# Two group weighings and two pairs of additions leave the gaps of the next chunk's softmax for the stretch behind the last one

**Profiler page.** How to read it: one execution, slowest core, us unless ns; L and a number is a source line. 1 busy time by engine, 2 the same in 40 slices (tenths; PEclk the granted TensorE clock), 3 DMA queues, 4 the chain that set the end, 5 groups by cost and what they waited for, 6 DMA issues and landing times.

```text
span 6016.1 us, 81294 instructions
## 1 busy us (share of the span) xinstructions
PE 3609.7 (60%) x20528; PEld 3272.7 (54%) x20528; DVE 3587.4 (60%) x8191; ACT 2312.9 (38%) x5490; POOL 3134.0 (52%) x3142
## 2 busy tenths in 40 slices
PE   5888825555145557724666626566665666657666
PEld 3888824444145545514666625566654666546665
DVE  3865516666874443246666655566664666646666
ACT  3011104333143324434555403455544555445554
POOL 0277747777557770005666300666626666256662
PEclk9555557787577778866777658677776777767777
DMA  3233237666113330025555220555525554255553
GB/s 103 73 95 88 78 27 226 196 196 188 50 59 92 93 93 30 5 43 130 121 127 123 63 41 11 138 123 119 121 59 138 121 121 120 61 134 125 122 123 79
DMA packets 716749, 609.73 MB, mean 101 GB/s; under 512 B 471000, under 2 KB 611659, under 8 KB 715568
## 3 DMA queue, kind: packets, MB, share of 16 engines
q0 software_dynamic: 140800, 357.94, 22.0%
q1 hardware_dynamic: 575649, 248.42, 17.5%
HBM read 563.62 MB, written 42.34 MB: 101 GB/s over the span
## 4 chain that ended last, share of the span: by engine, by line
POOL 28%; PE 20%; issue 16%; DVE 14%; ACT 13%; DMA 6%; DVEq 1%; SPq 1%; ACTq 0%; POOLq 0%; PEldq 0%
POOL sb_rows L520 14%; POOL sorted_edges L485 7%; ACT sb_sel L1887 7%; PE bank_low L1946 7%; POOL sb_rows L1840 7%; DMA sb_rows<-row_table,sb_src_i 3%; ACT sb_sel L1890 3%; DVE sb_sums L2037 2%; PE bank_low L1240 2%; PE bank_high L1931 2%; PE bank_high L1511 1%; DVE sb_sums L873 1%; PE bank_low L1522 1%; PE bank_low L1025 1%; PE bank_high L1946 1%
## 5 line engine op out<-in xcount | busy, mean ns | idle before, releaser
L1840 POOL DMA_INDIRECT sb_rows<-row_table,sb_src_i x1760 | 1664.6, 946 | 1996.2 <-DMA dst_table<-sb_w 1047.2
L1946 PE MATMUL bank_low<-sb_sel,sb_rows 128*128 128x128 f32 x5280 | 976.1, 356 | 352.9 <-issue 338.1
L1946 PEld LDWEIGHTS bank_low<-sb_sel,sb_rows 128*128 128x128 f32 x5280 | 904.1, 264 | 361.6 <-issue 361.4
L2037 DVE TENSOR_TENSOR sb_sums<-sb_sums,bank_low 128x256 f32 x1320 | 554.0, 420 | 275.0 <-PE bank_low L1946 168.2
L520 POOL DMA_INDIRECT sb_rows<-v_table,sb_src_i x440 | 512.7, 1165 | 235.2 <-issue 129.8
L1931 PE MATMUL bank_high<-sb_sums 128*128 128x4 f32 x3520 | 465.1, 261 | 247.0 <-DMA sb_sums<-dst_table 192.3
L1931 PEld LDWEIGHTS bank_high<-sb_sums 128*128 128x128 f32 x3520 | 475.3, 214 | 250.0 <-issue 232.3
L520 POOL DMA_INDIRECT sb_rows<-k_table,sb_src_i x440 | 491.8, 1118 | 194.2 <-issue 134.0
L1887 ACT ACTIVATE sb_sel<-sb_w 128x128 f32<-128x128 f32 x1760 | 555.0, 385 | 0.0
L2025 DVE TENSOR_TENSOR sb_rows<-sb_rows,bank_low 128x1024 f32<-128x1024 f32 x440 | 527.0, 1212 | 6.5 <-DVE bank_low L2116 3.8
L1898 ACT ACTIVATE sb_sums<-sb_sums,sb_cols 128x512 f32<-128x512 bf16 x440 | 314.6, 715 | 527.2 <-PE bank_high L1931 276.2
(11 more groups left out here) (384 smaller groups left out, 7116.7 us busy)
## 6 DMA issues: line engine op xcount, KB each, us to landing
sb_sums<-q_table SPq DMA_DIRECT2D x440, 128.0 KB
sb_sums<-loc_rows SPq DMA_DIRECT2D x440, 128.0 KB
sb_rows<-in_dst_row SPq DMA_DIRECT2D x55, 512.0 KB, 3.8
sb_rows<-row_table,sb_src_i POOLq DMA_INDIRECT x1760
sb_sums<-dst_table SPq DMA_DIRECT2D x1760, 2.0 KB
sb_edge<-run_flags SPq DMA_DIRECT2D x288, 84.0 KB
sb_rows<-in_efT SPq DMA_DIRECT2D x55, 260.0 KB
row_table<-sb_h SPq DMA_DIRECT2D x4, 2843.8 KB
```

Source lines behind the costliest of these rows:

```text
L1840: pool.indirect_dma_start(out=m.rows[:, t % RING, :], out_offset=None, in_=m.row_table[:, :], in_offset=bass.IndirectOffsetOnAxis(ap=m.src ...
L1946: last = pe.matmul(f.products[q % 4][:, (2 * i + half) * P:(2 * i + half + 1) * P], m.rows[:, at, half * P:(half + 1) * P], m.sel[:, at, : ...
L2037: dve.tensor_tensor(w, w, bank, ALU.add).then_inc(f.on_added, 1)
```

**Old kernel.**

| what | value |
|---|---|
| median of the timed runs | 6020.49 us |
| the profiled execution | 6017.91 us, span 6016.1 us |
| busy: PE / DVE / ACT / POOL | 60% / 60% / 38% / 52% |
| chain of waits, by engine | POOL 28%, PE 20%, issue 16%, DVE 14%, ACT 13%, DMA 6% |
| row gathers of the four layers (L1840, POOL) | 1760, 1664.6 us busy, 946 ns each |
| additions (L2037, DVE) | 1320 in the group that the page shows, 420 ns each |
| weighings (L2025, DVE) | 440, 1212 ns each |
| granted TensorE clock, mean | 0.703 |

**Task.**

```python
def _gat_layer(x, src, dst, W, a_s, a_d, b, num_nodes):
    h = (x @ W).reshape(num_nodes, H, F)
    al_s = jnp.einsum('nhf,hf->nh', h, a_s)
    al_d = jnp.einsum('nhf,hf->nh', h, a_d)
    e = jax.nn.leaky_relu(al_s[src] + al_d[dst], 0.2)
    emax = jax.ops.segment_max(e, dst, num_segments=num_nodes)
    ee = jnp.exp(e - emax[dst])
    denom = jax.ops.segment_sum(ee, dst, num_segments=num_nodes)
    alpha = ee / (denom[dst] + 1e-16)
    out = jax.ops.segment_sum(alpha[:, :, None] * h[src], dst, num_segments=num_nodes)
    return out.reshape(num_nodes, H * F) + b
```

**Patch.** After a softmax, VectorE now weighs groups 4 and 5 too, behind the four that it weighed there before, with the additions of pairs 6 and 7 between them, as soon as it has loaded the node numbers of the chunk's second half (`late`) into registers. The gaps of the next softmax keep pairs 8 to 11, one in each of the first four, and the last two gaps are empty. TensorE produces pairs 8 and 9 ahead of the fifth `look`, and pairs 10 and 11 in the first half of the softmax.

```diff
 def fused_tensor(m, pe, layer):
         for i, g in enumerate(groups):
-            for q in old[2 * i:2 * i + 2] if i < 4 else []:
+            for q in old[2 * i:2 * i + 2] if i < 5 else []:
                 produce(q)
             look(c, g)
-        for q in old[2 * len(groups):8]:
+        for q in old[2 * len(groups):10]:
             produce(q)
         pe.wait_ge(f.on_scored, NC * layer + c + 1)
         pe.transpose(f.x, f.cells.rearrange("p h t -> p (h t)"), m.ident).then_inc(f.on_answered, 1)
         ends_to_rows(f.ends, ENDS, c)
+        for q in old[10:11]:
+            produce(q)
         rows_to_cols(f.chained[c % 2], CHAIN, f.cols, c)
-        for q in old[8:10]:
+        for q in old[11:12]:
             produce(q)
         pe.wait_ge(f.on_grown, NC * layer + c + 1)
         pe.transpose(f.grown_back, f.grown, cells)
-        for q in old[10:11]:
-            produce(q)
         ends_to_rows(f.sum_ends, SUM_ENDS, c)
-        for q in old[11:12]:
-            produce(q)
         rows_to_cols(f.sums_chained[c % 2], SUM_CHAIN, f.sum_cols, c)
 def soften(c, old, first):
         dve.tensor_copy(f.ends, f.second[:, 0:P:P - 1]).then_inc(f.on_asked, 1)
         if old:
-            add(pairs[6], first)
+            add(pairs[8], first)
 ...
         step.mark(dve.tensor_scalar(f.gap, f.gap, 0.0, None, ALU.min))
         if old:
-            weigh(c - 1, groups[4])
-            add(pairs[7], first)
+            add(pairs[9], first)
 ...
         dve.tensor_tensor(f.shift, f.x, f.most, ALU.subtract).then_inc(f.on_shifted, 1)
         if old:
-            weigh(c - 1, groups[5])
-            add(pairs[8], first)
+            add(pairs[10], first)
 ...
         step.mark(dve.tensor_tensor(f.brought, sum_before, f.shrunk, ALU.mult))
         if old:
-            add(pairs[9], first)
+            add(pairs[11], first)
 ...
-        if old:
-            add(pairs[10], first)
         dve.wait_ge(f.on_answered, answered(layer, c, SUM_COLS_IN))
 ...
-        if old:
-            add(pairs[11], first)
         dve.wait_ge(f.on_answered, answered(layer, c, TOTALS_IN))
 fused_vector, the loop over chunks, behind the softmax:
         if n > half:
             late = nodes(t + half, t + n)
+            for i in range(4, len(groups)):
+                weigh(c, groups[i])
+                if i == 4:
+                    for q in pairs[6:8]:
+                        add(q, late)
```

More of the change, by code:

```diff
@@ L2057, in soften @@
         if old:
-            pairs, groups = list(pairs_of(c - 1)), list(groups_of(c - 1))
+            pairs = list(pairs_of(c - 1))
         dve.wait_ge(f.on_answered, answered(layer, c, X_IN))
```

**Forecast.** VectorE's gap work was taken to delay the softmax chain: 3.1 us a chunk saved, 1.3 us lost behind the softmax, net 1.8 us times 72 chunks, 130 us, so 5890 us; range 5820 to 5970 us.

**After the run.** New time over old: 0.9771, so faster.

The changed kernel took 5881.64 us (median of 4 runs, 5875.17 to 5889.64) against 6020.74 us for the kernel before: a ratio of 0.9771, with a 95% interval of 0.9754 to 0.9788, or 139 us less.

The account below looks back on a forecast made before the run.

Parts of the forecast that it names:

- the moved VectorE work lay on the path in the softmax's gaps: In the softmax's gaps VectorE's work is longer than the answers, so it delays the chain; 3.1 us a chunk to win.
- 1.8 us a chunk: Net saving forecast for each whole chunk; times 72 chunks, 130 us.
- The softmax was to save 3.1 us: Two weighings leaving the gaps, about 1.13 us each, and the addition behind the ratio, about 0.87 us, save 3.1 us a chunk.
- The second weighing, The first weighing: One of two 1.20 us weighings leaving the softmax's gaps; with its overlap it held the chain about 1.13 us.
- the freed fifth gap: The addition behind the ratio leaves this softmax gap, saving about 0.87 us.
- The last gap, emptied: Emptying the softmax's other gap gives nothing, since its answer comes as late as the addition ended.
- The part behind the softmax was to become 1.3 us longer: Mean loss behind the softmax: 0.3 to 0.5 us where gathers end the wait, 2 us or more where looks do.
- About 1.0 us of register load: Behind the softmax, loading registers for the second half, about 1.0 us, stands ahead of the first moved weighing.
- TensorE's two pairs: Two pairs added for TensorE behind the softmax cost 2.03 us at its fast rate, 3.44 us at its slow one.
- the gathers' earlier release: Gathers begin earlier by what the softmax saves; their 30 us still fit a 34.3 us chunk. No separate chance given.
- The prediction's way to a slower kernel: Slow pairs every chunk, 3.44 us, plus 1 us register-load wait: 4.4 us lost against 3.1, about 6115 us; slower chance 0.07.

**Why the prediction held, and which of its terms were off.**

In what follows, a gap is a stretch of the softmax from one answer's use to the next on VectorE; six of them hold, or held, work for the chunk before. "Behind the softmax" is the stretch from its end to the next chunk's score, a look is TensorE's fetching of destination terms, which that score needs, and slow and fast rate are TensorE's at the two levels of its granted clock, 1.2 and 2.4 GHz.

**The main cause: the moved VectorE work lay on the path in the softmax's gaps and stands in idle time behind it.** In a gap, VectorE waits for an answer of another engine and meanwhile works for the chunk before; where that work is longer than the answer, it delays a chain that nothing else can shorten. The measured proof is a pair of runs of the kernel before with one additional operation of 1.2 us a chunk: in the second gap it cost 93 us in all (1.13 us a gap, in the mean of the trace), behind the softmax 25 us. The change took two weighings and two pairs of additions the same way, and the kernel went from 6020.74 to 5881.64 us while VectorE's busy time even grew, from 3587.4 to 3606.5 us.

The Trainium skill, in "Perfetto Trace Analysis", section "Identifying the Most-Contended Engine", calls the engine with the highest occupancy the most contended one (TensorE is judged by other measures) and says to optimize it first. Here no engine was above 60% before, and VectorE's share went up, to 61%; the gain was in the order of its work.

**The size: 1.8 us a chunk was forecast for 72 chunks, 130 us; the traces have 2.00 us over the 68 chunks compared, and the timed runs 139 us.** The net came out near in part by luck: the saving was forecast 0.47 us too large and the loss 0.65 us too large, and the two nearly cancel.

- *The softmax was to save 3.1 us; it saved 2.63 us.* The second weighing gave 1.11 us and the freed fifth gap 0.89 us, as forecast (1.13 and 0.87). The first weighing gave only 0.92 us: without it VectorE's work in the gap ends about when TensorE's answer does. That answer is late because pair 10 is now made ahead of it, at the slow rate: in one chunk VectorE's question was ready at 5380.62, TensorE was on pair 10 from 5379.28 for 1.96 us, and the answer's four small products took 0.82 us from 5381.16. In the run with VectorE's part alone nothing stands ahead of that answer, and this gap, empty there, took 1.71 us instead of 2.18.
- *The last gap, emptied, was to give nothing; it cost 0.32 us* (1.87 us to 2.19). This step of the prediction failed. It took TensorE's answer to come when the addition had ended, as in the chunk that was read, where the answer's transposition and four small products took 0.30 and 0.60 us, at the fast rate. After the change VectorE waits 1.46 us, and they took 0.43 and 1.01 us. The small products came at the slow rate in 28 of 76 last answers before, and in 76 of 76 after. It comes with TensorE's part of the change: with VectorE's part alone, and TensorE's order as before, they were slow in 17 of 76, and the last gap took 1.78 us. The granted clock in the second half of the softmax was 0.86 in a chunk of the kernel before, where pairs 8 and 9 had just been made in one piece (3.56 us), and 0.50, the 1.2 GHz level, in one of the kernel after, where pairs 10 and 11 are made apart and these two are gone from the softmax. The Trainium skill, in "TensorE: Matmul & The Clock Gate", section "What's actually happening", says that "the default state is throttled, and activity releases the throttle". The traces agree: in these two chunks TensorE made 32 products of pairs in the softmax before, and 16 after.
- *The part behind the softmax was to become 1.3 us longer; it became 0.65 us longer* (17.84 us to 18.49). The forecast mixed 0.3 to 0.5 us for chunks whose score waits for the gathers with 2 us or more for those whose score waits for the looks. Both were off. The 21 chunks that waited for the looks before were those in which TensorE's clock rose late: their first look took 1.71 us, the slow rate, and the part behind the softmax 18.49 us. After the change the first look was that slow in 1 of 68 chunks, so this kind nearly vanished, and its 2 us with it: the 56 chunks whose score waits for the looks now take 18.50 us, with the two pairs in them (2.02 us, the fast rate). In the chunks with the early rise the part grew more than forecast, from 17.57 us (45 chunks) to 18.46 (67). Why the clock rises early in nearly all chunks of this trace was not tested; with only the register load put elsewhere, 20 of 68 had the late rise. VectorE's share did not come free either: with its part alone moved, this part of the chunk grew from 17.84 to 18.26 us, and in 38 of 72 chunks VectorE came to the score without a wait.
- *About 1.0 us of register load was to stand in the way of the first moved weighing.* The trace shows 0.50 us of idle VectorE and, in the mean, 0.51 us of waiting TensorE. With the load put behind the weighing the kernel took 5878.54 us, no measurable difference in all; its chunks with an early rise of the clock were 0.30 us shorter (33.75 us against 34.05), but 20 of 68 had the late rise, against 1. By these chunks the load costs some 0.3 us a chunk, a third of the term; whether its new place makes the late rises more frequent is open, as there is one trace of each kernel.

**TensorE's half of the change was worth more than the prediction said.** It counted TensorE's two pairs only as a cost behind the softmax. With VectorE's part alone, and TensorE's order as before, the kernel took 5927.85 us, 0.9855 of the kernel before: 87 of the 139 us. There pairs 8 and 9 are still made in the softmax, 3.61 us for the two at the slow rate, and VectorE waits 1.03 us for pair 8 where the weighing had been, so the third gap stays at 3.00 us; in the whole change it is 1.88. The rest of the gain needs both parts: pairs 8 and 9 can be made ahead of the score only if their group is weighed by then, and the fifth gap can be emptied only if the pairs are made earlier.

**The rivals.** That the gathers' earlier release made the gain is excluded as the main cause. With VectorE's part alone pairs 8 to 11 are still made in the softmax (pair 8 from 4.4 us behind the score, 5.5 before), and 87 us of the gain are there. The traces say the same of the whole change: before, GpSimd waited in the softmax for these pairs, 2.0 us a chunk, and after it did not; but in 64 of 68 chunks of either it then waited about 4.5 us for the first products that TensorE makes behind the softmax, and went on 5.5 us after VectorE's first instruction there, in both kernels. So what the earlier release gave ended in a wait for products that hang on the softmax's end. The fewer waits for gathers (51 to 13 scores) do not come from earlier gathers, but from the looks, which end later with two pairs among them. The prediction's way to a slower kernel, 4.4 us lost a chunk behind the softmax to slow pairs and the register load, did not come: the pairs stand in the stretch where the granted clock was 1.00, and took 2.02 us in 62 of the 63 chunks where the trace has them in one piece.

**What bounds the part behind the softmax now** is three things that end almost level. With pairs 8 and 9 moved behind the last look, that part took 18.17 us instead of 18.46 in chunks with an early rise of the clock; it gained no more, since VectorE's moved weighing then ended last; 24 of 68 chunks had the late rise and took 19.54; and the pairs ran at the slow rate (3.76 us in a chunk) ahead of the softmax's first transposition, which came 0.6 us later in the mean: 5917.28 us, slower than the change.

**What to carry to other kernels.**

Work that fills the gap of a question and its answer is free only up to the answer's length: compare the two gap by gap in the timeline, and carry the excess to a place where the same engine idles, after checking that the engine that feeds it has its part done by then. When such work is moved, price both engines: here VectorE's part alone gave 87 of 139 us. And read TensorE's answers at both clock levels, because moving its products out of the softmax dropped the last answer to the lower one in all 76 chunks.

**What the runs showed of the hardware.**

- The same matmuls of two pairs took 3.56 us in the softmax of the kernel before and 2.02 us behind the fourth look of the kernel after. Over the program the products that go to the low banks fell from 976.1 to 885.9 us busy, while those of the high bank, which takes every fourth pair, rose from 252.2 to 307.8 us: pair 11, made in the softmax in both kernels, took 1.08 us in the chunk before and 2.08 in the chunk after. The two moved pairs became cheaper and the two left in the softmax dearer; all products together took 34.6 us less.
- How soon TensorE's clock rises behind the softmax divides the chunks in two kinds: before, 45 with a first look below 1.5 us took 35.70 us, and 23 with one of 1.71 us took 36.79. After, 67 of 68 are of the first kind, and the lengths of the layers' middle chunks, 34.9 to 37.6 us before, are 33.6 to 34.7 with one exception.
- A nearly equal order of work can have the two kinds in another share: the change with only a register load put elsewhere had 20 of 68 chunks of the second kind in its trace, and took as long in the timed runs.
